# Two graph layers on one core: six of eight banks at each pass boundary turned by VectorE in 32x32 blocks and moved by DMA

## The chip, the cores and the metric

The kernel runs on one core of one Trainium2 chip. The metric is the device time of one execution in microseconds (us); less is better. Every comparison is with the kernel before the change, on the same chip.

TensorE (PE in the profile) multiplies, its weight loads are shown as PEld; ScalarE is ACT, VectorE is DVE, GpSimd is POOL, and SyncE (SP) issues most of the DMAs.

## The reference, cut to what matters

```python
# x: (4096, 128), adj: (4096, 4096), evals: (4096,), t: (1,), W: (128, 128), b: (128,), all float32
def layernorm(v):                       # over the last axis, eps 1e-5
    return (v - v.mean(-1)) / sqrt(v.var(-1) + eps)

# layer 0: evecs is adj
x_spec = adj.T @ x                                      # pass 1
out0   = adj @ (exp(-evals * max(t, 1e-8))[:, None] * x_spec)   # pass 2
x      = layernorm(x + out0)
# layer 1
d      = rowsum(adj) ** -0.5            # 0 where the sum is 0
h      = d[:, None] * (adj @ (d[:, None] * x))          # pass 3
x      = layernorm(x + h @ W.T + b)
```

So the matrix adj (64 MB) is multiplied three times with a thin matrix of 128 columns. Between pass 1 and pass 2, and between pass 2 and pass 3, the 4096 x 128 result has to be ready again as the thin matrix of the next pass.

## The kernel before, in words

**Passes and units.** Each pass reads adj once, in 64 units of 1 MB: 128 partitions with 2048 float32 columns. Units are numbered 0 to 191 over the three passes; `PASS` is 64, `LAST` is 56. PSUM has eight banks of 128 x 512, and all eight accumulate during a pass. In passes 2 and 3 a unit belongs to one bank and one group: eight units (one for each bank) make a group, and a group multiplies with four 128 x 128 tiles of the thin matrix. So unit 136 is the first unit of the second group of pass 3.

**One unit.** SP loads it into one of ten `raw` buffers (`RAWS`). ACT copies it, rounded to a shorter float format, to `high` (`split_high`, six buffers); DVE subtracts to get the rest, `low` (`split_low`, five buffers). PE multiplies twelve times 128 x 512: high with the low part of the thin matrix, high with its high part, then low with its high part. The last four are line 452 of the profile; they are the ones that need `low`. The thin matrix is split the same way into `stat_high` (ACT) and `stat_low` (DVE), two buffers each. `products_done` counts finished units. ACT may write the high of a unit when PE has finished the unit six before it, DVE the low when PE has finished the unit five before, and SP may load it when DVE has made the low of the unit ten before it.

**The order on each engine is written out by hand**, and each engine works through its own list in order. An instruction that waits holds up all that stands behind it on its engine.

**A boundary.** PSUM holds the result of a pass with its 128 columns along the partitions, and the next pass wants the rows there. So each bank is turned: ACT copies it to an `evac` buffer (`evacuate`, line 285), PE transposes four 128 x 128 tiles back into the same bank (`turn`, line 494), and DVE reads it. At the first boundary DVE multiplies by the coefficients and writes to `nodes` (`read_spectrum`, line 596). At the second it adds the residual x (`add_residual`, line 604), which SP has loaded back into `nodes` with two 1 MB DMAs (`reload_x`), because the first boundary wrote over it. A bank can take products of the next pass when DVE has read it (`bank_read`).

**Pass 3, a group on DVE and ACT.** While pass 3 runs, the rows of the next groups are normalised. DVE makes the statistics of a group (`row_stats`, lines 609 to 614), GpSimd takes the power of -0.5, DVE makes the factors (`scales`, lines 618 to 623), ACT scales the four tiles (`scale`, line 300), makes `stat_high` of them (line 271) and later normalises `nodes` (`normalise`, line 310), and DVE makes `stat_low` (line 583) and adds the bias (`add_bias`, line 629). All of this stands between the highs and lows of units.

**The end.** In the last units each finished bank is evacuated, multiplied by W (`weigh`, line 502), added and normalised (`layer` on DVE), and stored.

Of the kernel before, what the change touches and what calls it, by code (L numbers as in the profile page):

```python
# [5 lines left out]
def spectral_gcn_kernel(  # L6
# [6 lines left out]
):  # L13

# [21 lines left out]
    C = P  # L36
# [12 lines left out]
    RAWS = 10  # L49
# [12 lines left out]
    LAST_TILE = TILES - GROUP  # L62
    LAST_BANKS = [0, 4, 2, 3]
# [26 lines left out]
    with ctx:  # L90
# [13 lines left out]
        evac = [sb(f"evac{s}", [P, BANK]) for s in range(EVACS)]  # L104
        identity = sb("identity", [P, P])
# [28 lines left out]
        x_back = [sem(f"x_back{h}") for h in range(HALVES)]  # L134
# [13 lines left out]
        bank_read = sem("bank_read")  # L148
        row_step = sem("row_step")
# [26 lines left out]

        def tiles_of(g):
            return slice(g * GROUP, (g + 1) * GROUP)
# [8 lines left out]
        def _(sp):  # L187
# [16 lines left out]
            def reload_x(h):  # L204
                sp.wait_ge(stat_ready, GROUPS + (h + 1) * GROUPS // HALVES)
                groups = slice(h * GROUPS // HALVES, (h + 1) * GROUPS // HALVES)
                sp.dma_start(nodes.rearrange("p (g m) c -> p g (m c)", g=GROUPS)[:, groups, :],
                             x.rearrange("(g p) n -> p g n", p=P)[:, groups, :]).then_inc(x_back[h], 16)

            for u in range(UNITS):  # L210
# [7 lines left out]
                if u == PASS + LAST:  # L218
                    reload_x(0)
                if u == PASS + LAST + RAWS:  # L220
                    reload_x(1)
# [12 lines left out]
        def _(act):  # L234
# [27 lines left out]
            def stat_high_part(G):  # L262
# [7 lines left out]
                source = scaled[:, :, :] if pas == 2 else nodes[:, tiles_of(g), :]  # L270
                act.activation(stat_high[G % STATS][:, :, :], source, ACT.Copy).then_inc(stat_high_ready, 1)

            def evacuate(c):
# [3 lines left out]
                elif pas == 1:  # L277
                    act.wait_ge(products_done, PASS + LAST + k + 1)
                elif k % HALF_BANKS == HALF_BANKS - 1:
                    act.wait_ge(products_done, PASS - HALVES + k // HALF_BANKS + 1)  # L280
                else:
                    act.wait_ge(bank_done, k - k // HALF_BANKS + 1)
                if c >= EVACS:
                    act.wait_ge(turned, c - EVACS + 1)
                act.activation(evac[c % EVACS][:, :], psum[k][:, :], ACT.Copy).then_inc(evacuated, 1)  # L285

            def evacuate_first_half():
                act.wait_ge(half_done, 1)
                act.wait_ge(turned, 3 * BANKS - EVACS)
                for h in range(2):  # L290
                    cols = slice(h * HALF_BANK, (h + 1) * HALF_BANK)
                    act.activation(evac[(3 * BANKS - 1) % EVACS][:, cols], psum[BANKS - 1][:, cols], ACT.Copy)\
# [38 lines left out]
            evacuate(0)  # L331
            evacuate(1)
            evacuate(2)
            stat_high_part(GROUPS)
            evacuate(3)
# [501 lines left out]
```

## Time and profile before

| what | value |
|---|---|
| three runs | 553.08, 553.20, 554.24 us; median 553.2 us |
| the profiled execution's own time | 553.37 us |
| its span in the profile | 551.6 us |
| TensorE | 540.4 us busy, 98% |
| VectorE | 503.2 us busy, 91% |
| ScalarE | 445.5 us busy, 81% |
| GpSimd | 50.7 us busy, 9% |
| DMA queue 1 | 206.53 MB, 91.8% of 16 engines |
| granted TensorE clock | 1.00 in every stretch but the last 12 us |

The span ends a little before the execution's own time does: 553.37 - 551.6 = 1.8 us lie around it. A line number such as L576 is a line of the kernel before. A row such as `low<-raw,high` names what is written and what is read. The time in front of a row is counted from the start of the span. "idle before" is how long the engine did nothing ahead of the row, with what released it. Consecutive instructions on an engine overlap by some 0.08 us, so what one costs in a row of many is read from one start to the next.

### The profile page before, as it was taken

The numbers are of one execution on the slowest core, as the hardware profiler recorded it, in microseconds if no ns is written. First come the engines' busy times: TensorE is split into PE (matmuls) and PEld (weight loads), VectorE is DVE, ScalarE is ACT, GpSimd is POOL, SyncE is SP. The second block draws the span as 40 slices with busy tenths as digits, with TensorE's granted clock in tenths as the row PEclk, the third lists the DMA queues.
The fourth block names the chain that finished last, engine by engine and source line by source line (L and its number), as shares of the span: only waits on it lengthen the run. The fifth ranks groups of instructions, "written<-read, shape, count | busy, mean of one in ns | idle before, by whom it ended". The sixth has DMA issues, their size and how long they took to land.

```text
span 551.6 us, 6747 instructions
## 1 busy us (share of the span) xinstructions
PE 540.4 (98%) x2444; PEld 447.3 (81%) x2444; DVE 503.2 (91%) x538; ACT 445.5 (81%) x548; POOL 50.7 (9%) x26
## 2 busy tenths in 40 slices
PE   6999999999999999999999999999999999999995
PEld 4778888888888888888888888888888888888885
DVE  5999989889897899998888888898999999999997
ACT  6999988878876997767777777779889889889675
POOL 0000000000000000500000000220220220220353
PEclk9999999999999999999999999999999999999998
DMA  9999999999999999999999999988999999997022
GB/s 340 416 420 421 417 421 420 418 419 420 419 419 421 422 421 423 421 421 421 422 420 421 415 422 414 423 311 329 371 399 405 413 415 415 399 356 295 0 77 77
DMA packets 32481, 208.21 MB, mean 377 GB/s; under 512 B 3520, under 2 KB 4416, under 8 KB 8256
## 3 DMA queue, kind: packets, MB, share of 16 engines
q1 hardware_dynamic: 31728, 206.53, 91.8%
q10 hardware_dynamic: 720, 1.25, 0.6%
q8 instruction: 19, 0.31, 0.2%
q14 instruction: 14, 0.11, 0.0%
HBM read 205.67 MB, written 2.10 MB: 377 GB/s over the span
## 4 chain that ended last, share of the span: by engine, by line
PE 92%; DMA 6%; DVE 0%; issue 0%; ACTq 0%; ACT 0%; POOLq 0%; POOL 0%; DVEq 0%
PE bank L452 21%; PE bank L443 21%; PE bank L446 21%; PE bank L403 9%; PE bank L412 9%; PE bank L408 9%; DMA raw<-in_adj_dram 6%; PE bank L494 1%; PE bank L502 1%; PE bank L427 0%; PE bank L423 0%; PE bank L424 0%; ACT high L250 0%; PE bank L466 0%; ACTq L239 0%
## 5 line engine op out<-in xcount | busy, mean ns | idle before, releaser
L576 DVE TENSOR_TENSOR low<-raw,high 128x2048 fp32r<-128x2048 f32 (+1 forms) x264 | 441.3, 1709 | 34.4 <-PE bank L452 14.3
L254 ACT ACTIVATE high<-raw 128x2048 fp32r<-128x2048 f32 x128 | 241.5, 1915 | 47.1 <-PE bank L452 46.7
L250 ACT ACTIVATE high<-raw 128x512 fp32r<-128x512 f32 (+1 forms) x136 | 136.3, 1005 | 22.5 <-DMA raw<-in_adj_dram 22.3
L452 PE MATMUL bank<-low,stat_high 128*128 128x512 f32 x508 | 137.4, 392 | 0.0
L443 PE MATMUL bank<-high,stat_low 128*128 128x512 f32 x508 | 136.2, 390 | 0.0
L446 PE MATMUL bank<-high,stat_high 128*128 128x512 f32 x508 | 135.9, 389 | 0.0
L446 PEld LDWEIGHTS bank<-high,stat_high 128*128 128x128 f32 x508 | 95.3, 188 | 20.1
L443 PEld LDWEIGHTS bank<-high,stat_low 128*128 128x128 f32 x508 | 95.1, 188 | 19.9
L452 PEld LDWEIGHTS bank<-low,stat_high 128*128 128x128 f32 x508 | 94.3, 188 | 18.8
L403 PE MATMUL bank<-high,stat_high 128*128 128x512 f32 x248 | 79.0, 393 | 5.4 <-ACT high L250 5.4
L412 PE MATMUL bank<-low,stat_high 128*128 128x512 f32 x248 | 78.8, 392 | 0.0
L408 PE MATMUL bank<-high,stat_low 128*128 128x512 f32 x248 | 78.6, 391 | 0.0
L553 POOL TENSOR_TENSOR rstd<-var_eps,minus_half 128x4 f32<-128x4 f32 x15 | 40.9, 2725 | 271.8 <-DVE var_eps L614 271.8
L403 PEld LDWEIGHTS bank<-high,stat_high 128*128 128x128 f32 x248 | 46.9, 189 | 15.4 <-issue 5.8
L412 PEld LDWEIGHTS bank<-low,stat_high 128*128 128x128 f32 x248 | 46.8, 189 | 11.0 <-DVE low L576 1.1
L408 PEld LDWEIGHTS bank<-high,stat_low 128*128 128x128 f32 x248 | 47.0, 189 | 9.7
L550 POOL TENSOR_TENSOR row_pow<-row_safe,minus_half 128x32 f32<-128x32 f32 x1 | 7.4, 7418 | 222.8 <-DVE row_safe L724 222.8
L310 ACT ACTIVATE nodes<-nodes,shift,rstd 128x128 f32<-128x128 f32 x62 | 25.6, 484 | 2.4 <-DVE shift L618 1.6
L285 ACT ACTIVATE evac<-bank 128x512 f32<-128x512 f32 x23 | 13.6, 597 | 16.2 <-PE bank L452 12.5
L250 ACT ACTIVATION_READ_ACCUMULATOR high<-raw 128x1 f32 x136 | 25.4, 187 | 0.0
L300 ACT ACTIVATE scaled<-nodes,d_shift,d_rstd 128x128 f32<-128x128 f32 x32 | 13.2, 485 | 9.2 <-DVE d_shift L623 9.2
L609 DVE BATCH_NORM_STATS2 stats<-nodes 128x6 f32<-128x128 f32 x60 | 13.0, 280 | 0.1
(62 smaller groups left out, 137.7 us busy)
## 6 DMA issues: line engine op xcount, KB each, us to landing
raw<-in_adj_t_dram SPq DMA_DIRECT2D x128, 1024.0 KB, 11.8
raw<-in_adj_dram SPq DMA_DIRECT2D x61, 1024.0 KB, 21.6
nodes<-in_x_dram SPq DMA_DIRECT2D x2, 1024.0 KB, 13.2
nodes<-in_x_dram SPq DMA_DIRECT2D x7, 256.0 KB, 21.9
out_dram<-nodes SPq DMA_DIRECT2D x7, 256.0 KB, 2.0
raw<-in_adj_dram SPq DMA_DIRECT2D x3, 512.0 KB, 7.7
raw<-in_adj_dram SPq DMA_DIRECT2D x2, 256.0 KB, 3.7
raw<-in_adj_dram ACTq DMA_DIRECT2D x2, 256.0 KB, 5.1
```

The costliest lines, as they stand in the source:

```text
L250: act.activation(high[u % HIGHS][:, cols], raw[u % RAWS][:, cols], ACT.Copy, accum_out=row_parts[:, tile:tile + 1, h * HALF_BANKS + p])\
L254: act.activation(high[u % HIGHS][:, cols], raw[u % RAWS][:, cols], ACT.Copy)\
L285: act.activation(evac[c % EVACS][:, :], psum[k][:, :], ACT.Copy).then_inc(evacuated, 1)
L310: last = act.activation(rows, rows, ACT.Identity, bias=shift[:, c, m:m + 1], scale=rstd[:, c, m:m + 1])
L403: pe.matmul(psum[h * HALF_BANKS + q][:, :], s_high, a_high[:, cols], start=(tile == 0), stop=False)
L408: pe.matmul(psum[h * HALF_BANKS + q][:, :], s_low, a_high[:, cols], start=False, stop=False)
L412: mm = pe.matmul(psum[h * HALF_BANKS + q][:, :], s_high, a_low[:, cols], start=False, stop=False)
L443: pe.matmul(psum[k][:, :], s_low[:, m, :], a_high[:, cols], start=(g == 0 and m == 0), stop=False)
L446: pe.matmul(psum[k][:, :], s_high[:, m, :], a_high[:, cols], start=False, stop=False)
L452: mm = pe.matmul(psum[k][:, :], s_high[:, m, :], a_low[:, cols], start=False, stop=(g == GROUPS - 1 and m == GROUP - 1))
L553: pool.tensor_tensor(rstd[:, c, :], var_eps[:, c, :], minus_half[:, 0:GROUP], ALU.pow)\
L576: dve.tensor_tensor(low[u % LOWS][:, cols], raw[u % RAWS][:, cols], high[u % HIGHS][:, cols].bitcast(fp32), ALU.subtract).then_inc(low_rea ...
```

## The change

At each boundary only banks 0 and 1 still go through ACT and PE (`TURNED = 2`). For banks 2 to 7 DVE transposes the bank directly from PSUM, in 32x32 blocks (`turn_blocks`, 128 x 512 each), into the tile `blocks`; that frees the bank at once. A 32x32 block transpose leaves each block in the wrong group of 32 partitions, so SP moves the blocks of all six banks with 16 DMAs, each of 32 partitions with 3 KB, into the tile `moved`; they are issued in two groups of eight in front of two neighbouring loads. DVE then reads `moved` instead of PSUM: `read_spectrum` and `add_residual` of banks 2 to 7 are put inside the groups of pass 2 and pass 3, one in each group. The spectrum goes to `scaled` and to a third `evac` buffer instead of `nodes`, so x stays in `nodes` and is not loaded again. The two new tiles take room, and the load ring has seven buffers instead of ten. In pass 3 the statistics of a group, its `scales` and the bias each stand one unit later than before, and the residual one unit ahead of the statistics.

```diff
-    RAWS = 10
+    RAWS = 7
+    TURNED = 2
+    MOVED = BANKS - TURNED
+    BLOCK = 32
+    QUADS = P // BLOCK
+    MOVES = QUADS * QUADS
+        blocks = sb("blocks", [P, QUADS, MOVED, GROUP, BLOCK])
+        moved = sb("moved", [P, QUADS, MOVED, GROUP, BLOCK])
...
-            def reload_x(h):
-                sp.wait_ge(stat_ready, GROUPS + (h + 1) * GROUPS // HALVES)
-                groups = slice(h * GROUPS // HALVES, (h + 1) * GROUPS // HALVES)
-                sp.dma_start(nodes.rearrange("p (g m) c -> p g (m c)", g=GROUPS)[:, groups, :],
-                             x.rearrange("(g p) n -> p g n", p=P)[:, groups, :]).then_inc(x_back[h], 16)
+            def move_blocks(pas, quads):
+                sp.wait_ge(blocks_turned, (pas + 1) * MOVED)
+                if pas:
+                    sp.wait_ge(bank_read, BANKS)
+                for q in quads:
+                    for a in range(QUADS):
+                        sp.dma_start(moved[a * BLOCK:(a + 1) * BLOCK, q].rearrange("p z m r -> p (z m r)"),
+                                     blocks[q * BLOCK:(q + 1) * BLOCK, a].rearrange("p z m r -> p (z m r)"))\
+                            .then_inc(blocks_moved, 16)
...
+                if u - PASS - RAWS in (2, 3):
+                    move_blocks(0, range(QUADS // 2) if u - PASS - RAWS == 2 else range(QUADS // 2, QUADS))
+                if u - 2 * PASS - RAWS in (5, 6):
+                    move_blocks(1, range(QUADS // 2) if u - 2 * PASS - RAWS == 5 else range(QUADS // 2, QUADS))
...
             for k in range(BANKS):
-                evacuate(BANKS + k)
+                if k < TURNED:
+                    evacuate(BANKS + k)
                 if k == 3:
                     scale(0)
                 if k == 5:
                     normalise(0).then_inc(normed, 1)
-                if k != 3:
-                    split_high(PASS + LAST + HIGHS + k - (k > 3))
-            split_high(2 * PASS + HIGHS - 1)
+                split_high(PASS + LAST + HIGHS + k)
...
-                if g == 0:
+                if g == 0 and k >= TURNED:
+                    pe.wait_ge(blocks_turned, (pas - 1) * MOVED + k - TURNED + 1)
+                elif g == 0:
                     pe.wait_ge(bank_read, (pas - 1) * BANKS + k + 1)
...
+            def turn_blocks(pas, k):
+                if pas:
+                    dve.wait_ge(products_done, PASS + LAST + k + 1)
...
+                dve.transpose(blocks[:, :, k - TURNED],
+                              psum[k].rearrange("p (m a r) -> p a m r", m=GROUP, a=QUADS)).then_inc(blocks_turned, 1)
...
             def add_residual(k):
-                if k % HALF_BANKS == 0:
-                    dve.wait_ge(x_back[k // HALF_BANKS], 16)
-                dve.wait_ge(turned, BANKS + k + 1)
                 rows = nodes[:, tiles_of(k), :]
-                dve.tensor_tensor(rows, group_tiles(psum[k][:, :]), rows, ALU.add).then_inc(bank_read, 1)
+                if k < TURNED:
+                    dve.wait_ge(turned, turn_number(BANKS + k) + 1)
+                    dve.tensor_tensor(rows, group_tiles(psum[k][:, :]), rows, ALU.add).then_inc(bank_read, 1)
+                else:
+                    dve.wait_ge(blocks_moved, 2 * 16 * MOVES)
+                    dve.tensor_tensor(by_block(rows), moved[:, :, k - TURNED], by_block(rows), ALU.add)\
+                        .then_inc(bank_read, 1)
...
             for u in range(2 * PASS + LOWS, ends[0] + LOWS + 1):
                 split_low(u)
                 h = (u - 2 * PASS) // BANKS
                 g = h + 1
-                if u % BANKS == 1 and 1 < g < GROUPS - 1:
+                if u % BANKS == 2 and 1 < g < GROUPS - 1:
+                    add_residual(g)
+                if u % BANKS == 3 and 1 < g < GROUPS - 1:
+                    dve.wait_ge(bank_read, BANKS + g + 1)
                     row_stats(g).then_inc(var_ready, 1)
+                if u == 2 * PASS + LAST - BANKS - 1:
+                    add_residual(GROUPS - 1)
...
-                if u % BANKS == (5 if g == 1 else 4) and g < GROUPS - 1:
+                if u % BANKS == 5 and g < GROUPS - 1:
                     scales(g)
...
-                if u % BANKS == 5 and g < GROUPS:
+                if u % BANKS == 6 and g < GROUPS:
                     add_bias(h)
                 if u % BANKS == 7 and g < GROUPS - 1:
                     stat_low_part(2 * GROUPS + g)
```

The first place is VectorE at the first boundary, before the change: `L596` is `read_spectrum`, `L583` a `stat_low`, `L576` the lows of units.

```order
L596 TENSOR_TENSOR nodes<-bank,coefs 128x512 x2
L583 TENSOR_TENSOR stat_low<-nodes,stat_high 128x512
L596 TENSOR_TENSOR nodes<-bank,coefs 128x512 x4
L576 TENSOR_TENSOR low<-raw,high 128x2048 x2
L596 TENSOR_TENSOR nodes<-bank,coefs 128x512
L576 TENSOR_TENSOR low<-raw,high 128x2048
L596 TENSOR_TENSOR nodes<-bank,coefs 128x512
L576 TENSOR_TENSOR low<-raw,high 128x2048 x3
L583 TENSOR_TENSOR stat_low<-nodes,stat_high 128x512
```

The same engine and place after the change: `L619` is `turn_blocks`, `L628` and `L632` are `read_spectrum`, `L601` a `stat_low` and `L594` the lows.

```order
L619 STREAM_TRANSPOSE blocks<-bank 128x4x128
L628 TENSOR_TENSOR scaled<-bank,coefs 128x512
L619 STREAM_TRANSPOSE blocks<-bank 128x4x128
L601 TENSOR_TENSOR stat_low<-scaled,stat_high 128x512
L628 TENSOR_TENSOR evac<-bank,coefs 128x512
L619 STREAM_TRANSPOSE blocks<-bank 128x4x128 x2
L594 TENSOR_TENSOR low<-raw,high 128x2048
L619 STREAM_TRANSPOSE blocks<-bank 128x4x128 x2
L594 TENSOR_TENSOR low<-raw,high 128x2048
L601 TENSOR_TENSOR stat_low<-evac,stat_high 128x512
L594 TENSOR_TENSOR low<-raw,high 128x2048 x10
L632 TENSOR_TENSOR scaled<-moved,coefs 128x4x4x32
```

Six block transposes stand where six reads stood; all of them now stand ahead of the second low of the pass's units (unit 66), the second `stat_low` stands ahead of the third, and the first read from `moved` comes ten lows later.

The second place is VectorE in one group of pass 3, before the change, from its statistics on: `L609` to `L614` are `row_stats`, `L618` to `L623` `scales`, `L629` the bias, `L583` the `stat_low`.

```order
L609 BN_STATS stats<-nodes 128x6 x4
L612 BN_AGGR moments<-stats 128x2 x4
L614 TENSOR_SCALAR var_eps<-moments 128x4
L576 TENSOR_TENSOR low<-raw,high 128x2048 x3
L618 SCALAR_TENSOR_TENSOR shift<-moments,rstd 128x4
L621 TENSOR_TENSOR d_rstd<-rstd,d_inv 128x4
L623 TENSOR_TENSOR d_shift<-shift,d_inv 128x4
L576 TENSOR_TENSOR low<-raw,high 128x2048
L629 TENSOR_TENSOR nodes<-nodes,small_sb 128x512
L576 TENSOR_TENSOR low<-raw,high 128x2048 x2
L583 TENSOR_TENSOR stat_low<-scaled,stat_high 128x512
L576 TENSOR_TENSOR low<-raw,high 128x2048 x2
```

The same group after the change: `L643` is the residual from `moved`, `L649` to `L654` are the statistics, `L658` to `L663` `scales`, `L669` the bias, `L601` the `stat_low`.

```order
L643 TENSOR_TENSOR nodes<-moved,nodes 128x4x4x32
L594 TENSOR_TENSOR low<-raw,high 128x2048
L649 BN_STATS stats<-nodes 128x6 x4
L652 BN_AGGR moments<-stats 128x2 x4
L654 TENSOR_SCALAR var_eps<-moments 128x4
L594 TENSOR_TENSOR low<-raw,high 128x2048 x2
L658 SCALAR_TENSOR_TENSOR shift<-moments,rstd 128x4
L661 TENSOR_TENSOR d_rstd<-rstd,d_inv 128x4
L663 TENSOR_TENSOR d_shift<-shift,d_inv 128x4
L594 TENSOR_TENSOR low<-raw,high 128x2048
L669 TENSOR_TENSOR nodes<-nodes,small_sb 128x512
L594 TENSOR_TENSOR low<-raw,high 128x2048
```

Between the factors (`d_shift`) and the `stat_low` there were three lows and the bias; now there are two lows and the bias. On ACT nothing moves within a group: after the high of the group's seventh unit comes `scale`, then `stat_high`, one high, `normalise`, and the other highs.

The third place is SP around the first boundary, after the change: `L228` are the loads, `L236` the moves.

```order
L228 DMA raw<-in_adj_t_dram 128x2048 x9
L236 DMA moved<-blocks 32x768 x8
L228 DMA raw<-in_adj_t_dram 128x2048
L236 DMA moved<-blocks 32x768 x8
L228 DMA raw<-in_adj_t_dram 128x2048 x66
```

The sixteen moves stand in front of the loads of units 73 and 74, and before the change no move stood there.

## Rows read from the trace of the kernel before

**Rows 1.** The page: engine busy times, share of the span, instructions; the chain.

```profile
PE 540.4 (98%) x2444; PEld 447.3 (81%) x2444; DVE 503.2 (91%) x538; ACT 445.5 (81%) x548; POOL 50.7 (9%) x26
PE 92%; DMA 6%; DVE 0%; issue 0%; ACTq 0%; ACT 0%; POOLq 0%; POOL 0%; DVEq 0%
```

**Rows 2.** Timeline, PE, first boundary: start, us, engine, line, instructions.

```profile
178.63 0.60 PE L494 MATMUL bank<-identity,evac 128*128 128x128 f32 x4
...
179.77 0.60 PE L494 MATMUL bank<-identity,evac 128*128 128x128 f32 x4
...
187.47 0.60 PE L494 MATMUL bank<-identity,evac 128*128 128x128 f32 x4
...
190.68 0.60 PE L494 MATMUL bank<-identity,evac 128*128 128x128 f32 x4
...
195.68 1.07 PE L452 MATMUL bank<-low,stat_high 128*128 128x512 f32 x4
```

**Rows 3.** Timeline, DVE, first boundary, with idle before.

```profile
180.40 0.69 DVE L596 TENSOR_TENSOR nodes<-bank,coefs 128x512 f32<-128x512 f32 x1 [0.44 <-PE bank L494]
...
190.52 2.28 DVE L576 TENSOR_TENSOR low<-raw,high 128x2048 fp32r<-128x2048 f32 x1
```

**Rows 4.** Timeline, DVE, second boundary and the first units behind it.

```profile
356.18 2.29 DVE L576 TENSOR_TENSOR low<-raw,high 128x2048 fp32r<-128x2048 f32 x1 [1.61 <-ACT high L254]
...
360.93 2.29 DVE L576 TENSOR_TENSOR low<-raw,high 128x2048 fp32r<-128x2048 f32 x1 [1.25 <-ACT high L254]
...
373.25 0.16 DVE L623 TENSOR_TENSOR d_shift<-shift,d_inv 128x4 f32<-128x4 f32 x1
373.33 0.69 DVE L629 TENSOR_TENSOR nodes<-nodes,small_sb 128x512 f32<-128x512 f32 x1
373.94 2.29 DVE L576 TENSOR_TENSOR low<-raw,high 128x2048 fp32r<-128x2048 f32 x1
377.61 2.29 DVE L576 TENSOR_TENSOR low<-raw,high 128x2048 fp32r<-128x2048 f32 x1 [1.39 <-ACT high L254]
...
380.97 4.50 DVE L576 TENSOR_TENSOR low<-raw,high 128x2048 fp32r<-128x2048 f32 x2 [0.46 <-ACT high L254]
```

**Rows 5.** Timeline, PE, pass 3, the low products of units 135 and 136.

```profile
384.51 1.07 PE L452 MATMUL bank<-low,stat_high 128*128 128x512 f32 x4
...
387.23 1.07 PE L452 MATMUL bank<-low,stat_high 128*128 128x512 f32 x4
```

**Rows 6.** Timeline, ACT, pass 3, the second group's scaling.

```profile
373.45 1.66 ACT L300 ACTIVATE scaled<-nodes,d_shift,d_rstd 128x128 f32<-128x128 f32 x4 [4.08 <-DVE d_shift L623]
375.14 0.63 ACT L271 ACTIVATE stat_high<-scaled 128x512 fp32r<-128x512 f32 x1
375.68 1.90 ACT L254 ACTIVATE high<-raw 128x2048 fp32r<-128x2048 f32 x1
```

**Rows 7.** Timeline, DVE, pass 3: the same place, one group apart.

```profile
416.96 4.49 DVE L576 TENSOR_TENSOR low<-raw,high 128x2048 fp32r<-128x2048 f32 x2
...
437.47 4.49 DVE L576 TENSOR_TENSOR low<-raw,high 128x2048 fp32r<-128x2048 f32 x2
```

**Rows 8.** Waits of DVE from 386 to 545: in total, times, longest.

```profile
DVE low L576 <- ACT high L254: 1.7, 3, 0.7
...
DVE low L576 <- PE bank L452: 0.7, 1, 0.7
```

**Rows 9.** Busy time of DVE in the last units, 512.0 to 543.5: length, busy.

```profile
512.00:543.50 31.50, 30.73 (x103) 1.00 0.11 42
```

**Rows 10.** Groups by form: busy us, mean ns of one, idle before.

```profile
L635 DVE SCALAR_TENSOR_TENSOR nodes<-bank,d_inv,nodes 128x128 f32<-128x128 f32 x28 | 7.8, 343 | 0.1
...
L591 DVE TENSOR_TENSOR stat_low<-nodes,stat_high 128x128 fp32r<-128x128 f32 x4 | 1.1, 286 | 4.5 <-ACT stat_high L259 4.5
```

**Rows 11.** DMA issues on the page: KB each, median us to landing.

```profile
out_dram<-nodes SPq DMA_DIRECT2D x7, 256.0 KB, 2.0
```

**Rows 12.** DVE from 120 to 160: length, busy, PE clock, DMA share, GB/s.

```profile
120.00:160.00 40.00, 36.49 (x21) 1.00 1.01 420
```

More of the change, by code:

```diff
@@ L175, in spectral_gcn_kernel, with turn_number, evac_of, spectrum @@
         block = ctx.enter_context(nc.Block())
+        def turn_number(c):
+            pas, k = divmod(c, BANKS)
+            return pas * TURNED + k
+        def evac_of(c):
+            return evac[turn_number(c) % EVACS]
+        def spectrum(g):
+            if g == 1:
+                return evac[TURNED].rearrange("p (m c) -> p m c", m=GROUP)
+            return scaled[:, :, :]
         def tiles_of(g):
@@ L507, in _ @@
                 row_products(u)
-            last_row_bank(0)
-            last_row_bank(1)
-            for k in range(2, BANKS):
+            for k in range(BANKS):
                 last_row_bank(k)
-                turn(k - 2)
-            bank_products(PASS)
-            turn(6)
-            bank_products(PASS + 1)
-            turn(7)
-            for u in range(PASS + 2, PASS + LAST):
+                if k in range(2, 2 + TURNED):
+                    turn(k - 2)
+            for u in range(PASS, PASS + LAST):
                 bank_products(u)
             bank_products(PASS + LAST)
-            for k in range(1, BANKS):
+            for k in range(1, TURNED + 1):
                 bank_products(PASS + LAST + k, between=lambda: turn(BANKS + k - 1))
-            bank_products(2 * PASS, between=lambda: turn(2 * BANKS - 1))
-            for u in range(2 * PASS + 1, ends[0] + 1):
+            for u in range(PASS + LAST + TURNED + 1, ends[0] + 1):
                 bank_products(u)
@@ new lines, in by_block @@
+            def by_block(rows):
+                return rows.rearrange("p m (q r) -> p q m r", q=QUADS)
+            def read_spectrum(k):
+                if k < TURNED:
+                    dve.wait_ge(turned, k + 1)
+                    dve.tensor_tensor(spectrum(k), group_tiles(psum[k][:, :]), per_tile(coefs, k), ALU.mult)\
+                        .then_inc(bank_read, 1)
+                else:
+                    dve.wait_ge(blocks_moved, 16 * MOVES)
+                    dve.tensor_tensor(by_block(spectrum(k)), moved[:, :, k - TURNED],
+                                      coefs[:, tiles_of(k)].unsqueeze(1).unsqueeze(3)
+                                      .broadcast_to([P, QUADS, GROUP, BLOCK]), ALU.mult).then_inc(bank_read, 1)
```

90 lines of the change are left out of this document (44 added, 46 removed).

## The prediction

> **What bounds the kernel now.** I read the page first: PE is busy 98% of the span and the chain that ended last is 92% PE, with DVE at 91% busy next [rows 1]. A kernel like this gains when PE gets less to do, so the second question is how far DVE is behind. For that I read the timelines of PE, DVE and ACT at both boundaries and through pass 3. PE takes 387.23 - 384.51 = 2.72 us for a unit [rows 5], so 21.76 us for a group of eight. DVE takes 437.47 - 416.96 = 20.51 us for a group in pass 3, without a wait [rows 7]. DVE has 1.25 us to spare in a group, no more. Its distance from PE is shortest just behind the second boundary: the low of unit 136 is there at 380.97 + 2.29 = 383.26 [rows 4], and PE wants it at 387.23 [rows 5], a distance of 4.0 us. In the last units DVE is busy 30.73 of 31.50 us [rows 9]: there the end hangs on DVE as much as on PE. A late DVE is therefore not given back at the end.
>
> **What PE saves.** At the first boundary a turn costs 179.77 - 178.63 = 1.14 us together with the three products of a bank, which take 3 x 2.72 / 12 = 0.68, so 0.46; between units it costs 190.68 - 187.47 - 2.72 = 0.49 [rows 2]. Turns 2 to 5 go at the first price and turns 6 and 7 at the second: 4 x 0.46 + 2 x 0.49 = 2.8 us. At the second boundary six go at 0.49: 2.9 us. Together 5.7 us. If PE stays the bound, that is the gain.
>
> **First boundary on DVE.** Six transposes stand for six reads. I have no row of a transpose. A pass over 128x512 costs 373.94 - 373.33 = 0.61 us from start to start [rows 4], and no pass of that size is quicker in the trace; the slowest DVE work over as many elements is four residual updates of 128x128 at some 0.28 us, 1.12 us [rows 10]. I take 0.65, near the 0.61, because a transpose is one plain pass, and keep 0.61 to 1.12 for the range. The critical low is that of unit 67: now it is there at 190.52 + 2.28 = 192.80 [rows 3], 2.9 us before PE wants it at 195.68 [rows 2]. PE comes 2.8 us earlier. DVE loses four waits on turns, the first 0.44 [rows 3], together about 1.7, and gets a `stat_low` of 0.61 ahead of this low. 2.9 - 2.8 + 1.7 - 0.6 = 1.2 us are left, less 0.2 for six transposes at 0.65. So PE does not wait there and the 2.8 us arrive. Six reads move on into pass 2, where DVE has the time: 36.49 us busy of 40 [rows 12].
>
> What the Trainium skill says on this, in "VectorE: DVE Perf Modes", section "The three transpose paths": VectorE needs 311 ns for 128x128 in bf16. A pass over 128x128 takes 286 ns here [rows 10], so, if all four quarters of a bank paid the difference, an estimate after that page would be 0.1 us on each transpose and 0.6 us more at each boundary. No run here shows it yet.
>
> **The moves.** Sixteen DMAs of 96 KB at each boundary. At 420 GB/s [rows 12] one takes 0.23 us, 3.7 us for sixteen; in its place two reloads of 1 MB go (5.0 us for both). The other end is that each waits for the one before it, 2.0 us as a store of 256 KB takes to landing [rows 11], 32 us. I take 0.23 to 0.5, nearer to the first, because the loads also stream one behind another. What hides them is the ring: seven buffers at 2.72 us are 19.0 us from the issue of a load to the end of its low; landing 2.0, its own bytes 2.5 (1 MB at 420 GB/s), ACT 1.9 [rows 6] and DVE 2.3 are 8.7, so 10.3 us are left. Moves up to 10.3 / 16 = 0.64 us each cost nothing, nor does a ring of seven. SP's own wait costs nothing: `move_blocks` stands ahead of load 73, which waits for the low of unit 66, and that stands behind the last transpose on DVE. The loads queued behind it have the same 10.3 us.
>
> The Trainium skill speaks against these moves, in "SBUF — State Buffer", section "Door 1: The DMA port swizzle": a transfer over 32 partitions reaches 8 of 16 ports, 189 GB/s at 1 MiB. By it, as an estimate, a move takes 0.5 us and sixteen 8.3 us; the sum stays, but 2.0 us of cover remain, which makes the rival of the moves likelier. No row here shows a transfer over 32 partitions.
>
> **Second boundary and pass 3 on DVE.** This is where I expect the gain to go. I follow DVE's own time, since it is what runs out.
> - It reaches unit 136 earlier. 2.8 us come from the first boundary. The two waits for ACT at 356.18 and 360.93, 1.61 + 1.25 = 2.9 us [rows 4], go, because six evacuations that waited for PE no longer stand ahead of ACT's highs. Transposes take the place of residuals: six times 0.65 - 0.61, +0.2. That is -5.5 us. PE is 5.7 earlier too, so the distance stays 4.0.
> - Six residuals now stand inside the groups: 6 x 0.61 = +3.7 us.
> - `scales` is one unit later, with the order on ACT as it was. This very order exists once in the kernel before, in the second group's `scales`. There ACT waits 4.08 us for the factors, then takes 373.45 to 375.14 for scaling, to 375.68 for `stat_high` and 1.9 for the next high [rows 6], and so frees DVE at 377.6, while DVE has only one low and the bias to do, to 376.2. It waits 1.39, and 0.46 at the next low, as `normalise` stands ahead of the following high [rows 4]. All other groups gave ACT one low more, 2.2 us, and did not wait [rows 7]. After the change the groups 2 to 5 wait 1.39 + 0.46 each and group 6 waits 1.39 (the last group's residual fills its second wait): +8.8 us.
> - A group on DVE is then 20.51 + 0.61 + 1.85 = 22.97 us against PE's 21.76. It loses 1.2 us in each, and the 4.0 are gone after 3.3 groups, about unit 162. From there on PE waits for DVE.
> - DVE's present waits late in pass 3, 1.7 + 0.7 = 2.4 us [rows 8], were slack, and go: -2.4 us.
>
> The sum over DVE's time to the end: -5.5 + 3.7 + 8.8 - 2.4 = +4.6 us. On the profiled execution that is 553.37 + 4.6 = 558.0; its own time lies 0.2 above the median, so the median becomes 553.2 + 4.6 = 557.8 us.
>
> **Rivals.**
> - PE stays the bound: 553.2 - 5.7 = 547.5 us. For it: a chain of 92% PE [rows 1], and that PE waits for no low now. Against it: it needs a DVE group under 21.76 us, so at most 0.6 us of waiting in a group where the same order shows 1.85. If only half of the waits come, DVE's sum is about +0.2 and the time is the same as before.
> - The passes are slow. Transposes at 1.12 instead of 0.65: +2.8 us at the second boundary, and at the first 2.8 - 1.0 = 1.8 of PE waiting: 562.4 us. If the six residuals through `moved`, walked in runs of 32, pay 1.12 too, +3.1 more: 565.5.
> - The moves are slow. Above 0.64 us each, what is over delays the loads: at 1.0 us, 16 - 10.3 = 5.7 us at each boundary, 11.4 in all, 569 us. For it: each moves only 32 partitions. Against it: the loads stream.
> - The change does not save PE time because banks come free later. A bank is free when its transpose is done, which follows the bank's last product directly; I see no sign of it and give it nothing of its own.
>
> **How the numbers follow.** DVE becomes the bound with passes near 0.65: 0.63, 557.8 us, with a range of its own of 556.6 to 560. Slow passes 0.13. Slow moves 0.08. PE stays the bound 0.11. Half of the waits 0.05. The measurement tells 0.2%, 1.1 us, from no change. Faster 0.11, same 0.05, slower 0.84. The range reaches up through most of the slow passes to 564.5 and down to 554.6, and leaves out the faster case, and most of the slow moves.
>
> **What would show it.** PE's line 494 should have 16 instructions instead of 64. Each group of DVE in pass 3 should take about 23.0 us and show two waits on ACT of about 1.4 and 0.5 us, around the seventh unit's bias and the `stat_low`. ACT should wait some 4 us for `d_shift` in each. PE should run without a wait up to about unit 160 and then wait for DVE's low and for ACT's high, and longest near the change to the last group, whose `stat_low` comes late. A transpose should take 0.65 to 0.75 us in its row. The moves should land before the first read of `moved` wants them. The prediction is wrong if DVE's groups take less than 21.8 us, if PE waits at the first boundary, or if DVE or ACT wait for a DMA.

## The result, and the profile after

The kernel after the change takes 557.72 us (median of 6 runs, 556.97 to 559.84) against 553.68 us before (6 runs, 553.08 to 554.24): a ratio of 1.0081 [1.0061, 1.0101], 4.0 us slower. The prediction said 557.8 us.

The execution that was profiled is one of the longer ones, 559.15 us with a span of 557.4 us, so its trace has 559.15 - 553.37 = 5.8 us to explain, not 4.0. The page of the kernel after, engine times and chain:

```profile
PE 538.8 (97%) x2396; PEld 441.6 (79%) x2396; DVE 509.4 (91%) x550; ACT 438.2 (79%) x536; POOL 50.7 (9%) x26
...
PE 58%; DVE 13%; ACT 12%; issue 9%; DMA 6%; POOL 0%; ACTq 0%; POOLq 0%; DVEq 0%
```

PE's busy time fell by 1.6 us only, although 48 small matmuls are gone; the number is blurred, as four matmuls behind a stall are shown with 1.20 us instead of 1.07. The chain says more. It was 92% PE [rows 1], and now it runs through PE, DVE and ACT in turns: the three wait for each other.

Where they do so is seen on DVE's timeline from the second boundary on (start, us, engine, line, operation, names, idle before and its releaser), in the kernel after:

```profile
340.19 2.29 DVE L594 TENSOR_TENSOR low<-raw,high 128x2048 fp32r<-128x2048 f32 x1 [0.46 <-PE bank L476]
...
366.21 0.71 DVE L619 STREAM_TRANSPOSE blocks<-bank 128x512 f32<-128x512 f32 x1
366.84 2.25 DVE L594 TENSOR_TENSOR low<-raw,high 128x2048 fp32r<-128x2048 f32 x1
...
369.20 0.16 DVE L663 TENSOR_TENSOR d_shift<-shift,d_inv 128x4 f32<-128x4 f32 x1
...
373.55 2.29 DVE L594 TENSOR_TENSOR low<-raw,high 128x2048 fp32r<-128x2048 f32 x1 [1.38 <-ACT high L284]
...
376.90 6.70 DVE L594 TENSOR_TENSOR low<-raw,high 128x2048 fp32r<-128x2048 f32 x3 [0.45 <-ACT high L284]
383.51 0.69 DVE L643 TENSOR_TENSOR nodes<-moved,nodes 128x512 f32<-128x512 f32 x1
...
396.66 2.29 DVE L594 TENSOR_TENSOR low<-raw,high 128x2048 fp32r<-128x2048 f32 x1 [1.38 <-ACT high L284]
...
400.01 2.29 DVE L594 TENSOR_TENSOR low<-raw,high 128x2048 fp32r<-128x2048 f32 x1 [0.46 <-ACT high L284]
```

These rows answer [rows 4] and [rows 7]. The pair 1.38 and 0.45, which the kernel before has once, comes again a group later at 396.66 and 400.01. A group takes 400.01 - 376.90 = 23.11 us where it took 20.51. From 386 us to the end these waits for ACT's highs come nine times, 8.7 us in all, and DVE has none for PE. ACT's side of the same moment, which answers [rows 6]:

```profile
369.40 1.65 ACT L328 ACTIVATE scaled<-nodes,d_shift,d_rstd 128x128 f32<-128x128 f32 x4 [4.59 <-DVE d_shift L663]
...
371.62 1.90 ACT L284 ACTIVATE high<-raw 128x2048 fp32r<-128x2048 f32 x1
```

ACT stands idle for 4.59 us until DVE has `d_shift` at 369.20. Only then does it scale and make the next high, which ends at 373.52, and DVE, out of work since 372.2, starts at 373.55. PE pays at the end. Its waits from 380 to 557, then the first and the longest of them:

```profile
PE bank L467 <- DVE stat_low L601: 3.0, 1, 3.0
PE bank L526 <- ACT evac L313: 1.7, 1, 1.7
PE bank L504 <- DVE evac L696: 1.3, 1, 1.3
PE bank L476 <- DVE low L594: 1.2, 4, 0.6
...
468.37 1.19 PE L476 MATMUL bank<-low,stat_high 128*128 128x512 f32 x4 [0.21 <-DVE low L594]
...
508.18 1.20 PE L467 MATMUL bank<-high,stat_low 128*128 128x512 f32 x4 [3.05 <-DVE stat_low L601]
```

### The profile page after: what moved, and what is told of

Same layout as the page of the kernel before. It is cut to its first block, busy times and chain, and to the rows that moved or that the text cites. A ratio compares the mean times of both kernels' runs of the same rounds, so it can differ in the third digit from the quotient of the medians.

```text
span 557.4 us, 6668 instructions
## 1 busy us (share of the span) xinstructions
PE 538.8 (97%) x2396; PEld 441.6 (79%) x2396; DVE 509.4 (91%) x550; ACT 438.2 (79%) x536; POOL 50.7 (9%) x26
## 3 DMA queue, kind: packets, MB, share of 16 engines
q10 hardware_dynamic: 720, 1.25, 0.6%
## 4 chain that ended last, share of the span: by engine, by line
PE 58%; DVE 13%; ACT 12%; issue 9%; DMA 6%; POOL 0%; ACTq 0%; POOLq 0%; DVEq 0%
PE bank L476 10%; PE bank L470 10%; PE bank L467 10%; PE bank L425 9%; PE bank L434 9%; PE bank L430 9%; ACT high L284 9%; DVE low L594 9%; DMA raw<-in_adj_dram 4%; DMA raw<-in_adj_t_dram 2%; ACT scaled L328 1%; ACT nodes L338 1%; DVE stats L649 1%; DVE nodes L675 1%; DVE moments L652 1%
## 5 line engine op out<-in xcount | busy, mean ns | idle before, releaser
L594 DVE TENSOR_TENSOR low<-raw,high 128x2048 fp32r<-128x2048 f32 (+1 forms) x264 | 441.2, 1708 | 37.2 <-ACT high L284 20.0
L328 ACT ACTIVATE scaled<-nodes,d_shift,d_rstd 128x128 f32<-128x128 f32 x32 | 13.2, 483 | 28.5 <-DVE d_shift L663 28.5
L313 ACT ACTIVATE evac<-bank 128x512 f32<-128x512 f32 x11 | 6.5, 594 | 9.2 <-PE bank L476 6.9
L301 ACT ACTIVATE stat_high<-scaled 128x512 fp32r<-128x512 f32 x15 | 9.5, 633 | 5.2 <-DVE scaled L632 3.5
## 6 DMA issues: line engine op xcount, KB each, us to landing
raw<-in_adj_dram SPq DMA_DIRECT2D x3, 512.0 KB, 8.3
```

Of the source, the lines that this page charges most:

```text
L328: last = act.activation(scaled[:, m, :], nodes[:, g * GROUP + m, :], ACT.Identity, bias=d_shift[:, g, m:m + 1], scale=d_rstd[:, g, m:m + 1])
L594: dve.tensor_tensor(low[u % LOWS][:, cols], raw[u % RAWS][:, cols], high[u % HIGHS][:, cols].bitcast(fp32), ALU.subtract).then_inc(low_rea ...
```

## The experiments

My theory: what the change saves on PE does arrive, and is lost in pass 3, because VectorE makes the scales one unit later while ScalarE's scaling stayed in its place, so that each waits for the other once a group. The rival: transposes and moves themselves are the price. All eight kernels were timed against the kernel before, in two groups with a median before of 553.49 us (13 runs) and 553.55 us (15 runs).

### The waits taken away on ScalarE's side

The kernel after, with ScalarE's order changed: one more high ahead of the scaling, and the normalise one high later.

```diff
-                if g < GROUPS - 1 and u % BANKS == 6:
-                    scale(g)
                 if g < GROUPS - 1 and u % BANKS == 7:
-                    normalise(g).then_inc(normed, 1)
+                    scale(g)
+                if 1 < g < GROUPS and u % BANKS == 0:
+                    normalise(g - 1).then_inc(normed, 1)
```

> The changed kernel with ACT's list alone altered in pass 3: the high of a group's eighth unit stands ahead of the scaling instead of behind it, and the normalising one high later. Theory (order): DVE loses 1.85 us in each group because the factors come one unit later while ACT still owes it the high of the eighth unit. With that high made first, DVE's group should fall from 23.1 to about 21.2 us, under PE's 21.76, the waits of 1.4 and 0.5 us go, PE no longer waits at the end of pass 3, and the time is about 549 us, 0.8 to 1.0% under before. Rival (moves and ring): the gain was lost to the transfers and the short ring; then this edit changes nothing and the time stays near 557.7 us.

Measured: 548.37 us (547.42 to 549.3, 4 runs), ratio 0.9906 [0.9891, 0.9922]. It is 9.4 us faster than the kernel after and 5.1 us faster than the kernel before. Its DVE rows, then one of ACT, then PE's waits over the run:

```profile
396.81 6.69 DVE L594 TENSOR_TENSOR low<-raw,high 128x2048 fp32r<-128x2048 f32 x3
...
417.92 4.49 DVE L594 TENSOR_TENSOR low<-raw,high 128x2048 fp32r<-128x2048 f32 x2
...
391.35 1.63 ACT L328 ACTIVATE scaled<-nodes,d_shift,d_rstd 128x128 f32<-128x128 f32 x4
...
PE bank L425 <- ACT high L280: 5.2, 1, 5.2
PE bank L504 <- DVE evac L696: 0.7, 1, 0.7
PE bank L476 <- DVE low L594: 0.2, 1, 0.2
```

The group is 417.92 - 396.81 = 21.11 us, under PE's 21.76 [rows 5]; that is the 20.51 of before plus one residual of 0.61. The scaling shown starts without an idle time ahead of it; over the whole run ACT waits 5.7 us for `d_shift` instead of 28.5. Of PE's waits in pass 3 only the 0.7 at the very end is left, which the kernel before has as well; the 5.2 is at the start of the run and the 0.2 in pass 2. From 376 us on, no low on DVE waits for a high. DVE stands idle for more than 0.2 us only once, 1.90 us for the moved blocks at 382.31, and has the room for it. Transposes, moves and the kept x are all still there, so they are not what made the kernel after slow.

### The waits alone, in the kernel before

The kernel before, with VectorE's factors and bias one unit later, as in the change, and nothing else.

```diff
-                if u % BANKS == (5 if g == 1 else 4) and g < GROUPS - 1:
+                if u % BANKS == 5 and g < GROUPS - 1:
                     scales(g)
-                if u % BANKS == 5 and g < GROUPS:
+                if u % BANKS == 6 and g < GROUPS:
                     add_bias(h)
```

> The kernel before with two steps of pass 3 alone put one unit later on DVE, as in the change: the factors at the sixth unit in every group and the bias at the seventh. Nothing else. Theory (order): five groups get the two waits, about 8.8 us, and a group on DVE takes 20.51 + 1.85 = 22.4 us; less the 2.4 us of slack DVE has late in pass 3, plus nothing saved on PE: about 560 to 561 us. Rival (moves and ring): the order costs nothing, 553.7 us.

Measured: 560.16 us (559.95 to 560.56), ratio 1.012 [1.0105, 1.0135]. DVE's timeline of this kernel, and PE's longest wait in pass 3:

```profile
399.89 2.29 DVE L576 TENSOR_TENSOR low<-raw,high 128x2048 fp32r<-128x2048 f32 x1 [1.38 <-ACT high L254]
...
403.24 4.50 DVE L576 TENSOR_TENSOR low<-raw,high 128x2048 fp32r<-128x2048 f32 x2 [0.46 <-ACT high L254]
...
422.41 2.29 DVE L576 TENSOR_TENSOR low<-raw,high 128x2048 fp32r<-128x2048 f32 x1 [1.38 <-ACT high L254]
...
PE bank L443 <- DVE stat_low L583: 3.0, 1, 3.0
```

Without a transpose on VectorE, a block or a move, the order by itself makes the two waits, a group of 422.41 - 399.89 = 22.52 us, and a loss of 6.7 us. It is slower than the kernel after, which at least saves PE's work.

### VectorE's order put back

The other way to end the mismatch: the kernel after with VectorE's four steps of pass 3 one unit earlier, as they were.

```diff
-                if u % BANKS == 2 and 1 < g < GROUPS - 1:
+                if u % BANKS == 1 and 1 < g < GROUPS - 1:
                     add_residual(g)
...
-                if u % BANKS == 5 and g < GROUPS - 1:
+                if u % BANKS == (5 if g == 1 else 4) and g < GROUPS - 1:
                     scales(g)
```

(The statistics and the bias move in the same way.)

> The kernel after the change, but with VectorE's order of pass 3 put back as it stands in the kernel before: residual at the second unit of a group, statistics at the third, scales at the fifth (sixth in the second group), bias at the sixth. Transposes, moves, the kept x, the ring of seven and ScalarE's own order stay as after. ORDER THEORY (what was paid is the two waits of 1.38 and 0.45 us per group that VectorE has because its scales come one unit later while ScalarE's scale stays where it was): the waits go except in the second group, the group on VectorE falls to about 21.1 us, PE is reached no more, and the time is about 550 us (549 to 551.5), with a wait of one or two us for the moved blocks at the first residual that reads them at most. RIVAL (VectorE's transposes and moves are the price, the order is incidental): 557 to 558, as after. A third outcome, 553 to 555, would say that the earlier residual now waits for the moved blocks in every group, or that half of the loss is elsewhere.

Measured: 551.66 us (550.7 to 551.83), ratio 0.9962 [0.9949, 0.9976]. DVE's timeline shows why it is 3.3 us behind the version with ScalarE's order changed:

```profile
372.39 2.29 DVE L594 TENSOR_TENSOR low<-raw,high 128x2048 fp32r<-128x2048 f32 x1 [1.39 <-ACT high L284]
...
375.75 4.49 DVE L594 TENSOR_TENSOR low<-raw,high 128x2048 fp32r<-128x2048 f32 x2 [0.46 <-ACT high L284]
383.51 0.69 DVE L643 TENSOR_TENSOR nodes<-moved,nodes 128x512 f32<-128x512 f32 x1 [3.27 <-DMA moved<-blocks]
```

The pair of waits stays in one group, and the first read of `moved`, a unit earlier here, finds the blocks not yet landed and stalls DVE for 3.27 us, more than the one or two I reckoned with. The expectation also said that PE is reached no more. It is, once: PE waits 1.1 us for the last group's `stat_low` and then 1.1 for an evacuation, and the time is just above the expected range. The order theory holds all the same: the other groups have lost the pair, and 6.1 of the 9.4 us come back. As to the residual, this run waits 1.39 + 0.46 + 3.27 = 5.1 us up to that read, and the kernel with ScalarE's order changed, with the residual a unit later, 1.90. In the kernel after the read at 383.51 waits for nothing, because DVE's other waits had held it up already. Of the orders that were run, the later one on both engines is the best; VectorE's earlier order with ScalarE's later one was not run.

### The ring alone

```diff
-    RAWS = 10
+    RAWS = 7
```

> The kernel before with seven load buffers instead of ten. Theory (order): seven cover the load's way with 10 us to spare, so the time is that of before, within 0.2%. Rival (ring): the short ring lets DVE or ACT wait for loads; then it is 2 us or more slower, and ACT waits for DMAs outside the first pass.

Measured: 553.75 us (553.28 to 553.98), ratio 1.0003 [0.9994, 1.0013]. Three buffers fewer cost nothing that the comparison can tell. There may be a little: the first product of pass 1's last stage starts at 176.36 to 176.59 in the three profiles with ten buffers and at 176.50 to 177.25 in the seven with seven, 0.45 us later on average. The latest of them is the kernel after:

```profile
177.25 0.39 PE L445 MATMUL bank<-high,stat_low 128*128 128x512 f32 x1
```

The starts differ by up to 0.75 us among kernels whose first pass is the same, so one profile of each doesn't settle it.

### The moves made wide

The kernel after, with two transfers over 128 partitions in place of each sixteen over 32, for the same bytes. The blocks then stay in their own 32 partitions, so this kernel leaves out the exchange and does not compute the reference's values; it serves for the time alone.

```diff
-    MOVES = QUADS * QUADS
+    MOVES = 2
...
-                for q in quads:
-                    for a in range(QUADS):
-                        sp.dma_start(moved[a * BLOCK:(a + 1) * BLOCK, q].rearrange("p z m r -> p (z m r)"),
-                                     blocks[q * BLOCK:(q + 1) * BLOCK, a].rearrange("p z m r -> p (z m r)"))\
-                            .then_inc(blocks_moved, 16)
+                half = slice(quads[0], quads[-1] + 1)
+                sp.dma_start(moved[:, half].rearrange("p q z m r -> p (q z m r)"),
+                             blocks[:, half].rearrange("p q z m r -> p (q z m r)")).then_inc(blocks_moved, 16)
```

> The changed kernel with the eight moves of 32 partitions in each place replaced by one DMA over all 128 partitions with the same bytes; the blocks then stay in their own 32 partitions, so the output is not that of the reference. Theory (order): what the moves cost is only the 1 us that PE waited in pass 2 of the profiled run; DVE's groups in pass 3 stay at 23.1 us and the time falls by 1 us or less, to about 557. Rival (moves): if the shape of the moves took the gain, the time falls to 548 or 549 us. In both, ACT's waits for DMAs behind the first boundary (5.8 and 3.8 us) should shrink to under 1 us each, since two such DMAs take 1.9 us each at 420 GB/s.

Measured: 557.26 us (557.16 to 557.5), ratio 1.0068 [1.0053, 1.0083]. It is 0.5 us below the median of the kernel after, and inside the spread of its runs (556.97 to 559.84). The windows from 188 to 205 us (length, DVE busy, PE clock, DMA share, GB/s), first the kernel after with its SP issues, one ACT row and two PE rows:

```profile
188.00:205.00 17.00, 15.39 (x8) 1.00 1.01 272
...
187.43 5.05 SPq L236 DMA_DIRECT2D moved<-blocks  x8
192.52 0.58 SPq L228 DMA_DIRECT2D raw<-in_adj_t_dram  x1
...
203.75 1.92 ACT L284 ACTIVATE high<-raw 128x2048 fp32r<-128x2048 f32 x1 [5.77 <-DMA raw<-in_adj_t_dram]
...
211.41 1.20 PE L467 MATMUL bank<-high,stat_low 128*128 128x512 f32 x4 [0.43 <-ACT high L284]
...
213.74 1.20 PE L476 MATMUL bank<-low,stat_high 128*128 128x512 f32 x4 [0.22 <-DVE low L594]
```

and the same stretch with wide moves:

```profile
188.00:205.00 17.00, 17.00 (x10) 1.00 1.01 408
```

The DMA engines are shown busy all the time in both, but move 272 against 408 GB/s. With narrow moves the 17 us hold 272 x 17 = 4.62 MB, of which 1.57 MB are the moves; the loads' 3.05 MB need 7.3 us at 420 GB/s [rows 12], so sixteen moves took 9.7 us, 0.61 us each. With wide moves the same sum gives 4.2 us, and ACT's longest wait for a load behind the boundary falls from 5.77 to 1.33 us, not quite under the 1 us of the expectation. On PE the late loads cost 1.2 us in the kernel after: 0.7 around the row at 211.41 and 0.5 around the one at 213.74, counted from start to start against a pitch of 0.907 us for a piece. That the time stays at 557.3 us and does not fall to 548 or 549 speaks against the moves as the main price.

### Wide moves where the order is right

The kernel with ScalarE's order changed, and the wide moves (the diffs above, both).

> The kernel of e1_act_later with the moves of e4_flat_moves: two transfers of 128 partitions instead of sixteen of 32, the same bytes; the blocks stay in their partitions, so the values are wrong. It asks whether the sixteen moves still cost anything once the order is put right. ORDER THEORY: VectorE has room of a few us in pass 3, so only TensorE's waits of about 0.2 us in pass 2 go: 547.7 to 548.4, within 0.5 us of the 548.4 of e1. RIVAL (the moves' cost of 9.5 us of loads is passed on to TensorE by the late loads in passes 2 and 3): 546.5 or below.

Measured: 547.95 us (547.47 to 548.3), ratio 0.9898 [0.9885, 0.9912], 0.4 us below the 548.37 with narrow moves, and the ranges overlap. That is the outcome of the order theory; the rival's 546.5 did not come. The two medians put the narrow moves at 0.4 to 0.5 us in either order, and both differences lie within the spread of the runs, so cheaper moves would be worth about that at most.

### Twelve more transposes

The kernel after, each transpose issued twice.

```diff
+                dve.transpose(moved[:, :, k - TURNED],
+                              psum[k].rearrange("p (m a r) -> p a m r", m=GROUP, a=QUADS)).then_inc(spare_turned, 1)
                 dve.transpose(blocks[:, :, k - TURNED],
                               psum[k].rearrange("p (m a r) -> p a m r", m=GROUP, a=QUADS)).then_inc(blocks_turned, 1)
```

> The kernel after the change with each of the twelve transposes on VectorE issued twice (first into the destination of the moves, which the moves overwrite, then as before): the result is the same. 12 more of 0.64 us start to start, 7.7 us. VECTORE BOUND THEORY (in the kernel after, the end is set by VectorE, whose group takes 23.1 us against TensorE's 21.7): about 1.0 us of the 7.7 is hidden at the first boundary, and the rest goes through, 564 us (562.5 to 566), and TensorE's wait for stat_low ahead of the last group grows from 3.0 to some 8 us less what it waits earlier at the boundaries (about 3 more at each). RIVAL (TensorE bound, VectorE has room and only TensorE's waits at the boundaries count): 3 us or less of growth at the first boundary and 3.8 at the second that overlap with TensorE's present wait of 6.4 us in pass 3: 558 to 561.

Measured: 563.45 us (563.33 to 563.59), ratio 1.0179 [1.0163, 1.0194]: 5.7 us more than the kernel after, inside the theory's 562.5 to 566 and above the rival's 561. DVE's timeline at the second boundary, then PE's at the first:

```profile
340.98 2.29 DVE L596 TENSOR_TENSOR low<-raw,high 128x2048 fp32r<-128x2048 f32 x1 [0.46 <-PE bank L478]
...
350.99 0.71 DVE L621 STREAM_TRANSPOSE moved<-bank 128x512 f32<-128x512 f32 x1
351.62 0.67 DVE L623 STREAM_TRANSPOSE blocks<-bank 128x512 f32<-128x512 f32 x1
...
381.26 6.70 DVE L596 TENSOR_TENSOR low<-raw,high 128x2048 fp32r<-128x2048 f32 x3 [0.46 <-ACT high L286]
...
183.30 1.07 PE L469 MATMUL bank<-high,stat_low 128*128 128x512 f32 x4
...
192.70 1.20 PE L478 MATMUL bank<-low,stat_high 128*128 128x512 f32 x4 [1.58 <-DVE low L596]
...
195.55 1.13 PE L478 MATMUL bank<-low,stat_high 128*128 128x512 f32 x4
```

Second boundary: 381.26 - 340.98 = 40.28 us where the kernel after takes 376.90 - 340.19 = 36.71, so 3.6 more, all of six transposes. First boundary: from PE's first product of pass 2 to the low of unit 67, 195.55 - 183.30 = 12.25 us against 9.97 in the kernel after, 2.3 more; the rest of 3.7 was room that DVE had. Of these 2.3 us only 340.98 - 340.19 = 0.8 are left ahead of the second boundary: pass 1 ended 0.3 us earlier in this profile, and PE, already late, did not pay the 1.2 us for late loads. So the low of unit 136 comes 381.26 - 376.90 = 4.4 us later, and the profiled execution ends 563.47 - 559.15 = 4.3 us later. What DVE is late at the start of pass 3 goes through to the end, one for one. (The medians differ by 5.7 and these two executions by 4.3, because the profiled one of the kernel after is 1.4 above its median.)

The expectation was wrong in one particular: PE's wait for the last `stat_low` did not grow to 8 us less what it waits earlier; it is 3.04 us as before. DVE and PE are late together, and that wait is set inside the last two groups.

### ScalarE's order in the kernel before

The same edit as in the first experiment, on the kernel before.

> The kernel before the change with the one edit of e1_act_later: on ScalarE the split of a group's eighth unit stands ahead of that group's scale, and the normalise one split later. It asks whether the gain of e1 against before (5.1 us) is owed to the change, with its cost in order taken away, or to that edit by itself. THEORY (the kernel before is bound by TensorE, which has no wait in pass 3, so that time on VectorE and ScalarE is worth nothing; the change saves TensorE the 5.7 us that it no longer spends on transposes at the boundaries): 553.2 to 553.8, no change against before. RIVAL (the edit is a gain of its own): 549 to 551. Between would say both.

Measured: 553.45 us (552.83 to 553.98, 11 runs), ratio 0.9996 [0.9987, 1.0005]. The edit by itself is worth nothing; the gain belongs to the change, once its cost in order is taken away: 553.45 - 548.37 = 5.1 us.

## Why the prediction came out

**What PE saves (5.7).** Right boundary by boundary. In the kernel after, PE's products of pass 1's last stage begin at 177.25 and the low of unit 67 starts at 193.59; in the kernel before they begin at 176.59:

```profile
193.59 1.07 PE L476 MATMUL bank<-low,stat_high 128*128 128x512 f32 x4
...
176.59 0.39 PE L423 MATMUL bank<-high,stat_low 128*128 128x512 f32 x1
```

That is 16.34 us; before, 176.59 to 195.68 [rows 2] was 19.09. So 2.75 are saved, against the 2.8 of the sum. For the second boundary I take the kernel without PE waits in pass 2, the one with the right order and wide moves (its first turn there, its low of unit 136), and the first turn of the kernel before:

```profile
340.46 0.60 PE L516 MATMUL bank<-identity,evac 128*128 128x128 f32 x4
...
382.22 1.07 PE L474 MATMUL bank<-low,stat_high 128*128 128x512 f32 x4
...
342.57 0.60 PE L494 MATMUL bank<-identity,evac 128*128 128x128 f32 x4
```

That is 41.76 us, against 387.23 [rows 5] - 342.57 = 44.66 before: 2.9, as reckoned. The 5.1 us that remained of these 5.7 in the best order with real moves lack about 0.5: that is the size of the moves' cost and also of the later end of pass 1, and these runs don't divide it between the two.

**First boundary on DVE.** The transposes follow one another at 366.84 - 366.21 = 0.63 us, against the 0.65 taken. PE waited for none of its lows there: DVE's of unit 67 ends at 192.3, 1.3 us before 193.59; 1.0 was predicted. The twelve transposes take 702 ns on average, and 0.02 us more from start to start than a plain pass (0.61). The estimate of 0.6 us more at each boundary, which I had worked out from the price of 311 ns for 128x128 in bf16 that the Trainium skill gives ("VectorE: DVE Perf Modes", section "The three transpose paths"), did not come: for the float32 bank of four times that width the trace has 702 ns, not four times 311.

**The moves: the step that was off.** I took 0.23 to 0.5 us each, nearer the first, and the trace shows 0.61. That the form of the moves is the cause, and not their bytes, is shown by the control: as wide transfers the same bytes left the rate at 408 GB/s. The control changes three things at once, the 32 partitions, the number of transfers and their size, and no run tells them apart. The Trainium skill had the first of them in "SBUF — State Buffer", section "Door 1: The DMA port swizzle", by which a transfer over 32 partitions reaches half the ports; the measured 0.61 is a little above the 0.5 of the estimate after it, and the runs show the rate, not the ports.

Two more terms were missing. SP spends about 0.6 us on each issue (5.05 us for eight), so the loads behind them are also issued late. And the cover of 10.3 us was counted too high: it gave a load 2.0 + 2.5 = 4.5 us from issue to landing, as if no other load stood in the queue. The kernel before with a ring of seven, and without any moves, has

```profile
raw<-in_adj_t_dram SPq DMA_DIRECT2D x128, 1024.0 KB, 7.7
```

With this median of 7.7 us the cover is, as an estimate, 19.0 - 7.7 - 1.9 - 2.3 = 7.1 us, less than the 9.7 of the moves. So ACT waited 5.77 us in one place, and PE lost 1.2 us in pass 2. "PE should run without a wait up to about unit 160" failed by this, and so did the sign that DVE or ACT would not wait for a DMA, at a price of about 0.5 us in the medians. The read of `moved` itself waited in neither pass, as was said. The ring of seven was as predicted within what the comparison can tell.

**Second boundary on DVE (-5.5).** In the kernel before the stretch begins with

```profile
341.05 2.29 DVE L576 TENSOR_TENSOR low<-raw,high 128x2048 fp32r<-128x2048 f32 x1 [0.46 <-PE bank L452]
```

The low of unit 136 came at 376.90 instead of 380.97 [rows 4], 4.1 us earlier. The pieces: 0.66 lost by a later end of pass 1, 2.75 gained at the first boundary, 1.2 lost to the moves, and 3.2 gained at the second boundary (36.71 us against 380.97 - 341.05 = 39.92), for which the sum had 2.9 - 0.2 = 2.7. So the lead was 1.4 us smaller, by the moves and by the start, and that is also the 1.4 us by which this profiled execution is above the median of its kernel. The number is the same, but one profile doesn't show that it is the same time. For the profiled execution the sum said 558.0 us and 559.15 came. That the forecast meets the median to 0.1 us is therefore in part luck; that VectorE's waits in pass 3 turn the gain into a loss is not.

**Pass 3 on DVE (+3.7 +8.8 -2.4 = +10.1).** From the low of unit 136 to the end it was 559.15 - 376.90 = 182.25 us after and 553.37 - 380.97 = 172.40 before: +9.85. The group is 23.11 us where 22.97 was said, with waits of 1.38 and 0.45, where 1.39 and 0.46 were read off the one group that had this order already; their sum of 8.7 us in nine waits stands against the 8.8 of the prediction. PE, whose low of unit 136 starts at 383.48, met DVE first at 468.37, (468.37 - 383.48) / 2.72 = 31 units behind it, at unit 167 (about 162 was said), and waited longest at the last group's `stat_low`, 3.05 us. What the prediction did not say is a second wait right behind it: 1.73 us for ACT's evacuation, which had three highs to catch up.

**The rivals.** "PE stays the bound, 547.5 us" is wrong for the kernel as changed, and near the mark for it with ScalarE's order changed, at 548.37. Slow passes: a transpose measures 0.63 and the residuals through `moved` 685 ns, as before, so the runs of 32 cost nothing. Slow moves: half true. The moves did delay the loads, at 0.61 us each, although I let them cost only above 0.64; but it came to 1.2 us of PE's time and not to several at each boundary.

## What to carry to other kernels

When steps of one engine are moved by a unit, list the engine that consumes each result and move its order too: here a shift of four VectorE steps without ScalarE's scaling turned a gain of 5.1 us into a loss of 4.0. Look in the trace before for a place that already has the new order, even once; its waits were the price in every group, to 0.01 us. And count for each engine the time per group against the bound's: the engine with 1.25 us of room in 21.76 decides as soon as an edit gives it more than that.

## What the runs showed of the hardware that I had not expected

**The clock after a wait.** After PE's wait of 3.04 us for the last `stat_low`, the granted clock fell in some kernels and not in others. PE's rows with wide moves in the order of after, and the window from 505 to 510 us of the same kernel (length, PE busy, PE clock, DMA share, GB/s):

```profile
506.20 1.48 PE L465 MATMUL bank<-high,stat_low 128*128 128x512 f32 x4 [3.04 <-DVE stat_low L599]
507.47 1.91 PE L468 MATMUL bank<-high,stat_high 128*128 128x512 f32 x4
509.18 1.62 PE L474 MATMUL bank<-low,stat_high 128*128 128x512 f32 x4
...
512.77 1.16 PE L524 MATMUL bank<-small_sb,evac 128*128 128x128 f32 x8
...
505.00:510.00 5.00, 3.80 (x10) 0.69 1.01 413
```

Four products of 128x512 start 1.71 us before the next four, where 0.907 is usual: the lower of the two levels, 1.2 GHz, for a stretch, and 0.69 in the window's mean. With late scales in the kernel before the window holds 0.84, with doubled transposes the one from 510 to 515 holds 0.81. In the kernel after the same wait is followed by pieces of 1.07 us and a clock of 1.00. It cost nothing here: from 506.20 to the small matmul at 512.77 is 6.57 us with the slow clock, and 508.18 to 514.73 is 6.55 us in the kernel after with the fast one, since there PE waits 1.73 us for ACT's evacuation instead.

**A DMA share of 1.0 at two thirds of the rate.** In the window with narrow moves the engines are shown busy at a share of 1.01 while 272 GB/s are moved, against 408 with wide ones. The share alone doesn't tell that the transfers are poor; the GB/s beside it do.

**The price of an issue.** A transfer between partitions over 32 of them holds SP for 0.59 us in the median of the kernel after (0.51 to 0.87). In the same trace a load of 1 MB takes 0.33 us to issue in the median, but 0.58 and 1.42 us where it stands between the moves. Whether the issue itself takes this time or waits for room in the queue, the runs don't show.
